# Half of the k^T evictions of two attention layers move from ScalarE to VectorE, with semaphores of their own

**Trace summary.** How to read it: one execution, slowest core, us unless ns; L and a number is a source line. 1 busy time by engine, 2 the same in 40 slices (tenths; PEclk the granted TensorE clock), 3 DMA queues, 4 the chain that set the end, 5 groups by cost and what they waited for, 6 DMA issues and landing times. The chain is left out here.

```text
span 6714.5 us, 179939 instructions
## 1 busy us (share of the span) xinstructions
PE 5944.6 (89%) x76324; PEld 4336.4 (65%) x76324; DVE 5464.1 (81%) x10343; ACT 3639.7 (54%) x8176; POOL 3731.2 (56%) x1761
## 2 busy tenths in 40 slices
PE   7566666799998899999999999999788789999999
PEld 5566666677777755555555555555566578888888
DVE  7798998555548889999999999999666587788886
ACT  5455554434433488878888887888466522222221
POOL 1576776111101179999999999999422122222222
PEclk9777777899999999999999999999899999999999
DMA  3222221111102421111212211111121100000000
GB/s 101 74 75 70 54 53 51 40 48 51 34 14 105 143 81 40 52 40 44 47 37 62 47 44 40 44 46 31 56 86 58 46 6 8 8 8 8 8 8 7
DMA packets 390641, 314.64 MB, mean 47 GB/s; under 512 B 171686, under 2 KB 358569, under 8 KB 389324
## 3 DMA queue, kind: packets, MB, share of 16 engines
q1 hardware_dynamic: 384150, 302.84, 15.7%
q10 hardware_dynamic: 5686, 0.29, 0.1%
HBM read 194.99 MB, written 108.01 MB: 45 GB/s over the span
## 5 line engine op out<-in xcount | busy, mean ns | idle before, releaser
L2364 POOL TENSOR_TENSOR ss_ch<-ss_h,ss_c_all 128x2048 f32<-128x2048 f32 x511 | 2325.8, 4630 | 33.6 <-DVE ss_h L2393 23.1
L2393 DVE TENSOR_TENSOR_SCAN ss_h<-ss_decay,banks 128x1024 f32<-128x1024 f32 x1024 | 2256.5, 2266 | 64.1 <-PE banks L2280 63.5
L2280 PE MATMUL banks<-ss_diag,ss_dxT 128*32 128x256 f32 x32768 | 1970.2, 381 | 25.8 <-DVE ss_h L2393 17.1
L2280 PEld LDWEIGHTS banks<-ss_diag,ss_dxT 128*32 128x32 f32 x32768 | 1008.2, 110 | 807.9 <-DVE ss_h L2393 195.9
L2344 ACT ACTIVATE ss_decay<-ss_dt,ss_neg_a 128x510 f32<-128x510 f32 x2048 | 1358.1, 710 | 257.5 <-DVE ss_h L2393 251.2
L2731 POOL TENSOR_TENSOR pk_blockhot<-pk_onehot,pk_parts 128x2048 bf16<-128x2048 bf16 x96 | 345.5, 3628 | 930.9 <-DVE pk_parts L2957 930.9
L2335 ACT ACTIVATE ss_diag<-ident,ss_bT 128x128 f32<-128x128 f32 x2016 | 685.3, 387 | 184.3 <-PE banks L2280 184.3
L812 PE MATMUL banks<-ms_rprod,ident 128*128 128x128 f32 x2048 | 465.7, 399 | 313.6 <-POOL ms_rprod L936 307.7
L2287 PE MATMUL banks<-ss_ch,ss_stacked 128*32 128x256 f32 x8192 | 635.5, 382 | 45.3 <-POOL ss_ch L2364 40.3
L812 PEld LDWEIGHTS banks<-ms_rprod,ident 128*128 128x128 f32 x2048 | 432.2, 259 | 340.8 <-POOL ms_rprod L936 276.6
L1045 POOL TENSOR_SCALAR l_ln_mv<-l_ln_mv 128x2 f32<-128x2 f32 x64 | 15.1, 236 | 962.4 <-DVE l_ln_mv L1040 962.4
(11 more groups left out here) (328 smaller groups left out, 9982.1 us busy)
## 6 DMA issues: line engine op xcount, KB each, us to landing
ss_dt<-keep_dt SPq DMA_DIRECT2D x256, 128.0 KB, 4.1
ss_c_all<-keep_cn SPq DMA_DIRECT2D x512, 64.0 KB, 2.1
keep_v<-ms_cx_values SPq DMA_DIRECT2D x32, 512.0 KB, 2.8
l_va<-keep_v SPq DMA_DIRECT2D x32, 512.0 KB, 4.6
l_kf<-keep_k SPq DMA_DIRECT2D x32, 256.0 KB, 3.7
keep_x<-l_x SPq DMA_DIRECT2D x32, 256.0 KB, 2.1
keep_xc<-si_xc SPq DMA_DIRECT2D x16, 512.0 KB, 4.1
keep_zs<-si_zs SPq DMA_DIRECT2D x16, 512.0 KB, 5.1
```

The source lines that it names most:

```text
L2280: m = T_.matmul(inp[u % 2][s * CB:(s + 1) * CB, g, :, t * P:(t + 1) * P], inputs[i % 2][0][:, g, t, u * CB:(u + 1) * CB], diag[slot][:, g, ...
L2364: G_.tensor_tensor(ch[u // 2 % 4][:, :, :, :, :].rearrange("p j g n t -> p j (g n t)"), h[u // 2 % 4][:, :, :, :, :].rearrange("p j g n t ...
L2393: V.tensor_tensor_scan(whole(h[u // 2 % 4][:, u % 2, :, :, :]), whole(decay[u % 4]), whole(inp[u % 2]), 0.0, ALU.mult, ALU.add).then_inc(s ...
```

**Old kernel.**

- median of 3 runs: 6715.05 us (6713.0 to 6716.33)
- profiled execution: 6716.33 us, span in the trace 6714.5 us
- whole span: TensorE busy / VectorE / ScalarE / GpSimd: 89% / 81% / 54% / 56%
- attention of layer 0: first and last copy to kT start at: 1191.3 and 1936.8 us
- attention of layer 1: first and last copy to kT start at: 4787.4 and 5318.4 us
- layer 1, 5000 to 5100 us, busy: TensorE / VectorE / ScalarE: 85.94 / 62.24 / 60.73 us

**Computes.**

```python
x = x + L0_attn(layernorm(x))                    # matrix-state recurrence
x = x + L0_xattn(layernorm(x), ctx, ctx)         # attention of layer 0, strictly causal
x = x + L0_ffn(layernorm(x))
x = x + L1_attn(layernorm(x))                    # state-space scan
x = x + L1_xattn(layernorm(x), ctx, ctx)         # attention of layer 1, unmasked
x = x + L1_ffn(layernorm(x))                     # product keys

def _L1_xattn_ref(q, k, v, Wq, b_q, Wk, b_k, Wv, b_v, Wo, b_o):
    Q = (q @ Wq + b_q).reshape(B, Tq, H, DH)
    K = (k @ Wk + b_k).reshape(B, Tk, H, DH)
    V = (v @ Wv + b_v).reshape(B, Tk, H, DH)
    scores = jnp.einsum('bthd,bshd->bhts', Q, K) / jnp.sqrt(jnp.float32(DH))
    P = jax.nn.softmax(scores, axis=-1)
    out = jnp.einsum('bhts,bshd->bthd', P, V).reshape(B, Tq, D)
    return out @ Wo + b_o
```

**Modification.** The copies to kT of pairs 0, 2, 4 and 6 are taken out of ScalarE's program and put into VectorE's as `tensor_copy`; pairs 1, 3, 5 and 7 stay on ScalarE. The mark `kT_copied`, of 8 per sequence, becomes two of 4, one per engine, and TensorE's turning of q waits for that of its pair. In layer 0 the new generator stands last in VectorE's list of a round, in layer 1 second, right behind the row maxima and ahead of the work that finishes one sequence and enters another. The same is done in both stages; the arithmetic is unchanged.

```diff
--- before.py
+++ after.py
@@ -1083,7 +1083,7 @@
         self.kf_loaded, self.va_loaded = ([mark(f"{n}_loaded{i}", DMA) for i in range(2)] for n in ("kf", "va"))
         self.x_loaded, self.stored = ([mark(f"{n}{i}", DMA) for i in range(xs)] for n in ("x_loaded", "x_stored"))
         self.k_own, self.own, self.q_own = st.steps("k_own"), st.steps("vector"), st.steps("q_own")
-        self.k_split, self.k_turned, self.kT_copied = mark("k_split"), mark("k_turned", 8), mark("kT_copied", 8)
+        self.k_split, self.k_turned, self.kT_copied, self.kT_copied_v = mark("k_split"), mark("k_turned", 8), mark("kT_copied", 4), mark("kT_copied_v", 4)
         self.h1_turned, self.hT1_ready, self.q_projected, self.q_biased = mark("h1_turned"), mark("hT1_ready"), mark("q_projected"), mark("q_biased")
         self.q_split, self.q_repeated, self.q_turned, self.qT_copied = mark("q_split"), mark("q_repeated", 2), mark("q_turned", 8), mark("qT_copied", 8)
         self.scored, self.maximum = mark("scored", 16), mark("maximum", 16)
@@ -1220,7 +1220,7 @@
             if pair == 0:
                 T_.wait_ge(*self.q_split.at(b))
                 T_.wait_ge(*self.q_repeated.at(b))
-            T_.wait_ge(*self.kT_copied.at(b, pair + 1))
+            T_.wait_ge(*(self.kT_copied if pair % 2 else self.kT_copied_v).at(b, pair // 2 + 1))
             self.heads_down(T_, self.qps[b % self.splits], 2 * pair).then_inc(self.q_turned.sem, 1)
             yield
 
@@ -1254,6 +1254,14 @@
             m = T_.matmul(dst, a, row, start=i == 0, stop=i == len(todo) - 1, skip_group_check=True)
         return m
 
+    def turns_vector(self, V, b):
+        for pair in range(8):
+            if pair % 2 == 0:
+                V.wait_ge(*self.k_turned.at(b, pair + 1))
+                V.tensor_copy(self.pair_of(self.kT[b % 2], pair), self.bank[self.TURN][:, :]).then_inc(self.kT_copied_v.sem, 1)
+            yield
+            yield
+
     def maxima_vector(self, V, b):
         yield from nothing(3)
         for s in range(16):
@@ -1264,8 +1272,9 @@
 
     def turns_scalar(self, A, b):
         for pair in range(8):
-            A.wait_ge(*self.k_turned.at(b, pair + 1))
-            A.copy(self.pair_of(self.kT[b % 2], pair), self.bank[self.TURN][:, :]).then_inc(self.kT_copied.sem, 1)
+            if pair % 2:
+                A.wait_ge(*self.k_turned.at(b, pair + 1))
+                A.copy(self.pair_of(self.kT[b % 2], pair), self.bank[self.TURN][:, :]).then_inc(self.kT_copied.sem, 1)
             yield
             A.wait_ge(*self.q_turned.at(b, pair + 1))
             A.copy(self.pair_of(self.qT[b % 2], pair), self.bank[self.TURN][:, :]).then_inc(self.qT_copied.sem, 1)
@@ -1437,16 +1446,27 @@
             if pair == 0:
                 T_.wait_ge(*self.q_split.at(b))
                 T_.wait_ge(*self.q_repeated.at(b))
-            T_.wait_ge(*self.kT_copied.at(b, pair + 1))
+            T_.wait_ge(*(self.kT_copied if pair % 2 else self.kT_copied_v).at(b, pair // 2 + 1))
             self.heads_down(T_, qp, 2 * pair).then_inc(self.q_turned.sem, 1)
+            yield
+
+    def turns_vector(self, V, b):
+        for pair in range(8):
+            if pair % 2 == 0:
+                if b > 1:
+                    V.wait_ge(*self.rescored.at(b - 2, 2 * pair + 2))
+                V.wait_ge(*self.k_turned.at(b, pair + 1))
+                V.tensor_copy(self.pair_of(self.kT[b % 2], pair), self.bank[self.TURN][:, :]).then_inc(self.kT_copied_v.sem, 1)
+            yield
             yield
 
     def turns_scalar(self, A, b):
         for pair in range(8):
             if b > 1:
                 A.wait_ge(*self.rescored.at(b - 2, 2 * pair + 2))
-            A.wait_ge(*self.k_turned.at(b, pair + 1))
-            A.copy(self.pair_of(self.kT[b % 2], pair), self.bank[self.TURN][:, :]).then_inc(self.kT_copied.sem, 1)
+            if pair % 2:
+                A.wait_ge(*self.k_turned.at(b, pair + 1))
+                A.copy(self.pair_of(self.kT[b % 2], pair), self.bank[self.TURN][:, :]).then_inc(self.kT_copied.sem, 1)
             yield
             A.wait_ge(*self.q_turned.at(b, pair + 1))
             A.copy(self.pair_of(self.qT[b % 2], pair), self.bank[self.TURN][:, :]).then_inc(self.qT_copied.sem, 1)
@@ -1822,6 +1842,8 @@
                 now.append(after(1, forward_vector(V, n - 1)))
             if n + 2 < B:
                 now.append(enter_vector(V, n + 2))
+            if 0 <= n + 1 < B:
+                now.append(at.turns_vector(V, n + 1))
             rounds(now)
 
     def scalar(A):
@@ -2578,6 +2600,7 @@
 
     def vector(V):
         at.flow([(at.maxima_vector(V, b), b, at.MAXIMA) for b in range(B)]
+                + [(at.turns_vector(V, b), b, at.TURNS) for b in range(B)]
                 + [(at.finish_vector(V, b, x_ready), b, at.PROJECTED - 3) for b in range(B)]
                 + [(enter_vector(V, b), b, at.ENTERS) for b in range(B)]
                 + [(at.parts_vector(V, b), b, at.ENTERS + 9) for b in range(B)]
```

**After the run.** Run time went up by 0.62%.

| | before | after |
|---|---|---|
| median | 6714.85 us | 6758.65 us |
| lowest to highest of 4 runs | 6713.0 to 6716.33 us | 6751.82 to 6759.52 us |
| ratio, 95% interval | | 1.0062 (1.0048 to 1.0077) |
| profiled execution, span | 6716.33, 6714.5 us | 6756.8, 6755.0 us |

The account below looks back on a forecast made before the run. In layer 1 attention TensorE is busiest and waits mostly for VectorE. Layer 1 loses 26 us, layer 0 0 us, and about 3 us come back: +23 us, 6738 us, 8 times in 10 between 6714 and 6760.

Parts of the forecast that it names:

- layer 0: TensorE needs the copy only after other work, 0 us: Layer 0 attention: VectorE, busy 111.35 of 200 us, copies last in its round, TensorE needs it later; 0 us lost.
- layer 1: 0.4 us lost per copy, 26 us: Layer 1 attention: VectorE's idle time absorbs only part of four copies per sequence; 1.6 us per sequence, 26 us over 16.
- ScalarE's relief gives back at most 3 us: Layer 1 attention: at most TensorE's wait for kT on ScalarE returns, 2.1 us in 400, about 3 us over the stage.
- 0.69 us for VectorE's copy: Each kT copy on VectorE takes 0.69 us, judged from its 424 ns cast and 689 ns maximum; ScalarE's takes 592 ns.
- The counter-case: Both attention stages: lighter ScalarE brings exps and qT earlier, VectorE's idle time swallows all copies; about 5 us back each, 6705 us.

**Why the prediction was right in direction and range, and wrong in both terms of its sum.**

The forecast was slower by 23 us, 6738 us with 6714 to 6760; the kernel became 43.8 us slower, 6758.65 us. The direction and the range held, but the 23 us were placed in the wrong stage: layer 1, with 26 us forecast, cost 7.4, and layer 0, with 0 forecast, cost 34.2. That the sum still came inside the range, 1.35 us below its upper end, is luck: one term far too high stood against one far too low.

**The main cause** is that VectorE's copies come too late in layer 0. There TensorE turns k of a pair of heads, an engine copies the result out of the PSUM bank, and TensorE turns q into the same bank. From the start of one turning to that of the other it was only 1.06 to 1.26 us in the pairs that matter. ScalarE's copy just fitted (for the fifth pair one ended at 1582.19 us and q's turning followed at 1582.24); VectorE's, issued last in its round behind work for other sequences, did not: TensorE waited 24.8 us for it over the stage (0.7 us for kT before), each sequence took 51.42 us instead of 49.35, and the span from first to last turned maxima grew from 734.5 to 761.6 us. With the change in layer 0 alone the kernel was 34.2 us slower; with it in layer 1 alone 7.4 us; the sum, 41.6, agrees with the 43.8 of both. Moving the VectorE copies of layer 0 from the end of the round to right behind the row maxima, with nothing else changed, brought the whole loss down to 18.9 us. If the two layers add up, as 41.6 against 43.8 says, the position in the queue costs about 23 of the 34 us (18.9 less 7.4 leaves 11.5 in layer 0); about 12 remain also in the better place. The traces give a like share, 1.28 of 2.07 us per sequence; from the first to the last turned maxima it is 14.3 of 27.1 us. By the trace of the kernel with the copies moved ahead, the 0.79 us per sequence that remain are 0.23 from the slower copy, 0.29 from a copy that stands behind the row maximum and 0.27 from a maximum that comes later for VectorE's added work.

**Step "layer 0: TensorE needs the copy only after other work, 0 us".** This step failed. VectorE was idle enough there (111.35 us busy of 200), but a share of busy time says nothing of when a result is due. The other work was counted as if it were a whole round; in the rounds after an even pair's k there is only the second score pass and one score matmul group, and then q's turning. One row of the timeline, k turned at 1581.18 and q turned at 1582.24 us, gave the deadline; the copy has to fit in it. On the other side of the sum stood what was ahead in the queue: 1.88 us from the start of k's turning to the start of the copy, for the third pair. The Trainium skill, in PSUM — Partial Sum Buffer, section Engine vs sequencer instructions, says that "ScalarE/VectorE/GpSimdE queues are strict FIFO"; the trace agrees, in that this copy starts at 1587.72 us, right behind the operations issued ahead of it (a bias addition from 1587.12 us, 0.68 us long), though k's turning had begun at 1585.84.

**Step "layer 1: 0.4 us lost per copy, 26 us".** This term was far too large: with the copies in layer 1 alone the kernel was 7.4 us slower (interval about -0.7 to 12.8 us, so not clear of noise), 0.12 us per copy, and its trace has 3.8 us of them in the stage. In steady flow the copies cost little: 512.3 us against 511.6 from the first to the last turned maxima, and 513.6 with the copies in both layers. There the waits for maxima grew by 4.8 us in 400 (by 3.5 in a window that starts at the same point of the stage), but the wait for the normalised rows shrank by 6.3: as I read it, TensorE, later by one wait, found the other result ready. The forecast added each copy's delay to waits that do not add up in that way. Most of the loss in the stage lies in its first 40 us, before the pipeline is full: the first turned maxima come 3.1 us later, at a granted clock of 0.79 to 0.83 in the mean of that stretch instead of 0.91, in four of four kernels with the copies there and in neither of the two without. At the second fall from 2.4 to 1.2 GHz TensorE had been busy for 0.91 and 1.00 of 2 us in the windows up to it before, and for 0.60 and 0.94 with the copies; it then stayed down for some 10 us instead of 3. That the copies cause the longer falls rests on this agreement of six traces; it is not the lighter ScalarE, as the mean clock was 0.79 also with idle copies in their place, but what else in them does it was not tried.

**Step "ScalarE's relief gives back at most 3 us".** Nothing in the runs speaks against it. With an idle copy in place of each one that ScalarE gave away, the kernel with the change in layer 1 alone took 6722.41 us against 6724.85 without the idle copies, a difference inside their intervals, and the stage took 580.7 and 580.6 us in the traces.

**Step "0.69 us for VectorE's copy".** Right: 680 ns in both layers, against 586 on ScalarE. The same engine's cast of that shape from SBUF, not PSUM, took 419 ns in the median (393 to 1266; 96 casts of the query parts). The Trainium skill (VectorE: DVE Perf Modes, section Why PSUM operands drop a tier) says that a PSUM operand limits VectorE to one element per cycle for fp32; the trace agrees, in that the copy from PSUM takes 1.6 times as long as the median one from SBUF.

**The counter-case**, that both stages profit from a lighter ScalarE (6705 us), did not come: VectorE's idle time did not swallow the copies of layer 0, and TensorE's waits for ScalarE's qT there stayed at 7.2 us. In layer 1 the idle copies on ScalarE made no difference.

**What stays open.** The stretch after layer 0, whose code is the same in all kernels, took 435.0 us before and 440.0 after, with TensorE's granted clock at 0.94 and 0.93. In the other four kernels it took 433.8 and 433.9 us (copies of layer 0 moved ahead; layer 1 alone), 438.0 (layer 1 alone with idle copies) and 439.6 us (layer 0 alone), so it does not go by which layer was changed. Some 5 us of a single trace are thus no effect of any copy that can be told from these runs, and the differences between kernels are known no better. So it is elsewhere: from the start to the first turned maxima the three traces with layer 0 as before have 1222.6 to 1225.9 us, and for the last stage, unchanged in all, the six have 1349.8 to 1354.0. Of the 34.2 us of layer 0 alone the 27.0 between its first and last turned maxima are explained; the other 7 are not.

**What to carry to other kernels.**

Before work is moved to an engine with idle time, look for the deadline: the time in the trace between the producer and the next instruction that needs the result, and what stands ahead of it in the new engine's in-order queue. A short step in a chain that passes through one PSUM bank belongs near the head of its round. Even there 0.79 us per sequence were lost in layer 0: nothing was to spare, each copy takes 0.09 us longer, and it can stand behind, or push back, other work that TensorE waits for. Where an engine waits for several results of the same other engine, the waits are not simply added up: in layer 1 that for maxima grew while that for the normalised rows shrank.

**What the runs showed of the hardware that was not expected.**

TensorE's granted clock over the first 40 us of the attention of layer 1, where the copies change only when it waits and not its matmuls, was 0.79 to 0.83 with them and 0.91 without; its busy time for the same matmuls in the whole stage was 485.6 to 487.8 us against 480.2 and 481.9. A part of a difference between two kernels can thus be busy time that grew, with no new wait beside it.
